# Token phases of six and eight rows behind the attention of a Swin block with experts, and a new order of work in each turn

**Profile.** How to read it: one execution, slowest core, us unless ns; L and a number is a source line. 1 busy time by engine, 2 the same in 40 slices (tenths; PEclk the granted TensorE clock), 3 DMA queues, 4 the chain that set the end, 5 groups by cost and what they waited for, 6 DMA issues and landing times. The chain is left out here.

```text
span 4163.7 us, 216337 instructions
## 1 busy us (share of the span) xinstructions
PE 4093.7 (98%) x85892; PEld 3300.2 (79%) x85892; DVE 3406.9 (82%) x8870; ACT 3297.8 (79%) x6268; POOL 2123.4 (51%) x2446
## 2 busy tenths in 40 slices
PE   5999999999999999999999999999999999999998
PEld 3788888888888888888888888888888888888876
DVE  6888888888888888888888888888888888888884
ACT  3787888788788878888887888788788878888885
POOL 1455455555555555554555455455555555554554
PEclk8999999999999999999999999999999999999999
DMA  2233223322332332233233223322322332233231
GB/s 65 59 61 74 59 58 69 68 58 60 74 61 58 65 72 58 59 72 64 58 62 74 59 58 69 67 58 60 74 60 58 65 71 58 59 72 63 58 64 38
DMA packets 315779, 262.63 MB, mean 63 GB/s; under 512 B 183531, under 2 KB 315499, under 8 KB 315724
## 3 DMA queue, kind: packets, MB, share of 16 engines
q1 hardware_dynamic: 312824, 260.22, 31.0%
q10 hardware_dynamic: 2900, 1.61, 0.2%
HBM read 41.12 MB, written 19.27 MB: 15 GB/s over the span
## 5 line engine op out<-in xcount | busy, mean ns | idle before, releaser
L686 ACT ACTIVATE hT<-mm,drop 128x392 f32<-128x392 f32 x1536 | 853.6, 587 | 431.6 <-PE mm L367 409.4
L486 PE MATMUL mm<-w2s,hT 128*64 128x96 f32 x24576 | 1084.2, 246 | 0.9 <-ACT hT L686 0.9
L486 PEld LDWEIGHTS mm<-w2s,hT 128*64 128x64 f32 x24576 | 1050.0, 137 | 20.5 <-ACT hT L686 1.6
L1033 POOL TENSOR_TENSOR yb<-yb,b2s 128x384 f32<-128x384 f32 x512 | 547.6, 1070 | 500.6 <-ACT yb L607 500.6
L795 DVE SCALAR_TENSOR_TENSOR prob<-ps_s,score_scale,bias 128x588 f32<-128x588 f32 x512 | 421.8, 824 | 247.8 <-PE ps_s L424 220.6
L1007 POOL TENSOR_TENSOR ve<-mv,eps 128x4 f32<-128x4 f32 x256 | 51.6, 202 | 1102.6 <-DVE mv L773 1102.6
L1041 POOL TENSOR_TENSOR yb<-yb,gate 128x384 f32<-128x384 f32 x512 | 421.7, 834 | 356.8 <-DVE gate L905 356.8
L367 PE MATMUL mm<-tT_high,w_high 97*128 97x392 f16 (+1 forms) x1792 | 517.5, 337 | 5.7 <-ACT hT L686 2.8
L367 PE MATMUL mm<-tT_high,w_low 97*128 97x392 f16 (+1 forms) x1792 | 506.6, 329 | 0.0
L367 PE MATMUL mm<-tT_low,w_high 97*128 97x392 f16 (+1 forms) x1792 | 506.3, 329 | 0.0
L816 DVE TENSOR_TENSOR prob<-prob,rowinv 128x588 f32<-128x588 f32 x512 | 483.9, 945 | 17.7
(11 more groups left out here) (125 smaller groups left out, 7969.2 us busy)
## 6 DMA issues: line engine op xcount, KB each, us to landing
vd<-v SPq DMA_DIRECT2D x512, 384.0 KB, 5.6
x_in<-in_x SPq DMA_DIRECT2D x384, 42.0 KB
xr<-in_x SPq DMA_DIRECT2D x384, 42.0 KB
out<-acc SPq DMA_DIRECT2D x384, 42.0 KB
x_in<-in_x SPq DMA_DIRECT2D x128, 21.0 KB
xr<-in_x SPq DMA_DIRECT2D x128, 21.0 KB
out<-acc SPq DMA_DIRECT2D x128, 21.0 KB
w1s<-in_w ACTq DMA_DIRECT2D x1, 576.0 KB
```

What stands on the lines that cost most here:

```text
L486: ins = nc.tensor.matmul(ps[lanes, t * C:(t + 1) * C], hT[:, e * EC + j, tokens], w2s[:, e * EC + j, :], start=(j == 0), stop=(j == EC - 1))
L686: nc.scalar.activation(hT[:, n, 0:T], mm[bank(f"up{n}")][:, 0:T], ACT.Gelu, scale=drop[:, 1:2]).then_inc(gelu_done, 1)
L1033: nc.gpsimd.tensor_tensor(yb[e][:, :, :], yb[e][:, :, :], b2s[:, e:e + 1, :].broadcast_to([LANES, TILES, C]), ALU.add).then_inc(biased_don ...
```

**Starting point.**

- median of 3 runs: 4165.8 us (4162.39 to 4167.24)
- profiled execution, its own time: 4165.57 us
- its span in the profile: 4163.7 us
- granted TensorE clock, mean: 0.993
- PE busy, of the span: 98%, 85892 matmul records
- PEld / DVE / ACT / POOL busy: 79% / 82% / 79% / 51%
- DMA: 63 GB/s, 262.63 MB

**Task.**

```python
def _L0_conv_ref(x, w_qkv, pos_emb, w_out, b_out):
    x = jnp.roll(x, shift=(-DISP, -DISP), axis=(1, 2))       # DISP = 3
    q, k, v = jnp.split(x @ w_qkv.T, 3, axis=-1)             # then cut into 7x7 windows
    dots = jnp.einsum('bhwid,bhwjd->bhwij', q, k) * scale
    dots = dots + pos_emb[rel[:, :, 0], rel[:, :, 1]] + mask
    out = jnp.einsum('bhwij,bhwjd->bhwid', softmax(dots), v)
    ...
    out = out @ w_out.T + b_out
    return jnp.roll(out, shift=(DISP, DISP), axis=(1, 2))

def _L0_ffn_ref(x, gate_w, gate_b, w1, b1, w2, b2):
    probs = softmax(einsum('bsd,de->bse', x, gate_w) + gate_b)
    masked = probs * (among the top 2 of 4)
    masked = masked / (sum(masked) + 1e-9)
    h = gelu(einsum('bsd,edh->ebsh', x, w1) + b1[:, None, None, :])
    y = einsum('ebsh,ehd->ebsd', h, w2) + b2[:, None, None, :]
    return einsum('bse,ebsd->bsd', masked, y)

x = x + _L0_conv_ref(_ln_c(x), ...)
t = x + _L0_ffn_ref(_ln_t(x), ...)
```

**Change tried.** Behind the attention the work is no longer cut by strip but by phase. Strips go in pairs: the even strip's phase has six image rows (3 tiles, 336 tokens) and the odd strip's phase the row left over and its own seven, eight rows (4 tiles, 448 tokens). Output projection, residual, second norm, gate, FFN up and down and the store go over `tiles(odd)` tiles; oT holds both strips of a pair. Loops go over two turns per pass. Loads and stores are cut to match, 3 transfers a strip on average for 4. The order in a turn and the ring of banks are new on every engine; by the three ways above TensorE changes 12 times a turn. Nine 128-wide products a turn (up5, k0, q0, up10, up11, up0 to up3) are issued as two column halves, where three were (up5, up6, q0). Not shown of the diff: the same slices `0:tiles(odd)` on the other engines, and their new orders.

```diff
-RING = (("k0", 3), ("k1", 3), ("q2", 3), ("k2", 3), ("turn0", 2), ("turn1", 2), ("up4", 0), ("pad1", 5), ("up5", 0),
...
+RING = (("pad0", 6), ("turn6", 1), ("T1", 3), ("turn7", 1), ("up4", 0), ("down0", 0), ("up5", 0), ("att3", 1),
+        ("k0", 3), ("q0", 3), ("down1", 0), ("k1", 3), ("up6", 0), ("q1", 3), ("up7", 0), ("turn0", 2), ("turn1",
+        2), ("up8", 0), ("turn2", 2), ("k2", 3), ("up9", 0), ("q2", 3), ("out", 1), ("down2", 0), ("v0", 3),
+        ("pad1", 6), ("turn3", 2), ("up10", 0), ("up11", 0), ("att0", 2), ("v1", 3), ("turn4", 2), ("turn5", 2),
+        ("T2", 1), ("down3", 0), ("up0", 1), ("v2", 3), ("up1", 1), ("v3", 3), ("up2", 1), ("up3", 1), ("att1", 2),
+        ("gate", 1), ("att2", 2))
 DEPTH = 6
+LOOP = 2
+PHASE = TP * (TILES - 1)
+def tiles(odd):
+    return TILES - 1 + odd % 2
...
-        oT = sb("oT", [128, CHUNKS, TOKENS])
+        oT = sb("oT", [128, CHUNKS, 2 * T + SLOT - SIDE])
...
-            for d in range(-DEPTH, 1):
-                turn(d)
-            with eng.Fori(1, STRIPS - DEPTH) as d:
-                turn(d)
+            for d in range(-DEPTH, LOOP):
+                turn(d, d % 2)
+            with eng.Fori(LOOP, STRIPS - DEPTH, 2) as d:
+                turn(d, LOOP)
+                turn(d + 1, LOOP + 1)
...
+            def phase_pieces(tile, dram, i, odd):
+                low, high = strip_rows(i)
+                even_rows, odd_rows = tile[0:SIDE, :, :], tile[SLOT:SLOT + SIDE, :, :]
+                if odd % 2 == 0:
+                    a = cut(dram, low, 6)
+                    return (even_rows[:, 0:3, :], a[:, 0:5:2, :]), (odd_rows[:, 0:3, :], a[:, 1:6:2, :])
+                a, b = cut(dram, low - 1, 5), cut(dram, high, 3)
+                return ((even_rows[:, 0:3, :], a[:, 0:5:2, :]), (odd_rows[:, 0:2, :], a[:, 1:4:2, :]),
+                        (even_rows[:, 3, :], b[:, 1, :]), (odd_rows[:, 2:4, :], b[:, 0:3:2, :]))
...
-            def out_project(i):
+            def out_project(i, odd):
...
-                for t in range(TILES):
+                for t in range(tiles(odd)):
                     for c in range(CHUNKS):
-                        for lanes, tokens in halves(t):
+                        for lanes, tokens in halves(t, PHASE * (odd % 2)):
...
-            def ffn_up(s, n, parts=1):
+            def ffn_up(s, odd, n, parts=1):
...
-                product(ps[:, 0:T], lambda h: w1_hl[h][:, n * 128:(n + 1) * 128],
-                        lambda h: tT[h][:, 0:T], parts).then_inc(up_filled, 1)
+                product(ps[:, 0:tiles(odd) * TP], lambda h: w1_hl[h][:, n * 128:(n + 1) * 128],
+                        lambda h: tT[h][:, 0:tiles(odd) * TP], parts).then_inc(up_filled, 1)
-            def ffn_down(s, e):
+            def ffn_down(s, odd, e):
...
-                for t in range(TILES):
+                for t in range(tiles(odd)):
...
-                if p == 0 and not first(i):
-                    dve.wait_ge(out_filled, i)
+                if p == 0 and not (isinstance(i, int) and i < 2):
+                    dve.wait_ge(out_filled, i - odd % 2)
```

More of the change, by code:

```diff
@@ L248, in turns, with phase_tiles, moved, moved_before @@
         def turns(eng, turn):
-            for d in range(-DEPTH, 1):
-                turn(d)
-            with eng.Fori(1, STRIPS - DEPTH) as d:
-                turn(d)
+            for d in range(-DEPTH, LOOP):
[3 more added lines that the diff above has]
+                turn(d + 1, LOOP + 1)
             for d in range(STRIPS - DEPTH, STRIPS):
-                turn(d)
+                turn(d, d % 2)
         def first(s):
             return isinstance(s, int) and s == 0
+        def phase_tiles(s, odd):
+            if isinstance(s, int):
+                return s // 2 * 7 + 3 + 4 * (odd % 2)
+            return (s >> 1) * 7 + 3 + 4 * (odd % 2)
+        def moved(s, odd):
+            return (s * 3 + 2 + odd % 2) * 16
+        def moved_before(s, odd):
+            return (s * 3 - odd % 2) * 16
         @block.sync
         def _(sp):
-            def rows(dram, i):
+            def strip_rows(i):
                 low = i * WS + SHIFT
@@ L271, in rows, with cut, strip_pieces @@
                         skip_runtime_bounds_check_because="it is a row of image i >> 3")
[L272 to L279, removed]
+                return low, high
+            def cut(dram, first_row, count):
+                return dram[bass.ds(first_row, count), :, :].rearrange("r c e -> c r e")
+            def strip_pieces(tile, dram, i, odd):
+                low, high = strip_rows(i)
+                even_rows, odd_rows = tile[0:SIDE, :, :], tile[SLOT:SLOT + SIDE, :, :]
+                if odd % 2 == 0:
+                    a = cut(dram, low, WS)
+                    return (even_rows[:, 0:4, :], a[:, 0:7:2, :]), (odd_rows[:, 0:3, :], a[:, 1:6:2, :])
+                a, b = cut(dram, low, 4), cut(dram, high, 3)
+                return ((even_rows[:, 0:2, :], a[:, 0:4:2, :]), (odd_rows[:, 0:2, :], a[:, 1:4:2, :]),
+                        (even_rows[:, 2:4, :], b[:, 0:3:2, :]), (odd_rows[:, 2, :], b[:, 1, :]))
+            def phase_pieces(tile, dram, i, odd):
+                low, high = strip_rows(i)
+                even_rows, odd_rows = tile[0:SIDE, :, :], tile[SLOT:SLOT + SIDE, :, :]
+                if odd % 2 == 0:
+                    a = cut(dram, low, 6)
[3 more added lines that the diff above has]
+                        (even_rows[:, 3, :], b[:, 1, :]), (odd_rows[:, 2:4, :], b[:, 0:3:2, :]))
             def spread_values():
@@ L301, in _, with load_x @@
                     sp.dma_start(posr[at:at + WS, :].rearrange("p (r c) -> p r c", c=WS), near).then_inc(consts_in, 16)
-            def load_x(s):
-                a, b = rows(x, s)
+            def load_x(s, odd):
                 if first(s):
@@ L308, in load_x, with load_residual @@
                     sp.wait_ge(xhat_done, s)
-                move(pieces(x_in, a, b), x_loaded, True)
-            def load_residual(s):
-                a, b = rows(x, s)
+                move(strip_pieces(x_in, x, s, odd), x_loaded, True)
+            def load_residual(s, odd):
                 if first(s):
@@ L324, in value_blocks, with store, turn @@
                 spread_values()
-            def store(s):
-                a, b = rows(out, s)
+            def store(s, odd):
                 sp.wait_ge(acc_done, (s + 1) * E)
-                move(pieces(acc, a, b), stored, False)
-            def turn(d):
+                move(phase_pieces(acc, out, s, odd), stored, False)
+            def turn(d, odd):
+                if valid(d + 4):
+                    load_x(d + 4, odd + 4)
                 if valid(d + 2):
                     value_blocks(d + 2)
-                    load_residual(d + 2)
-                if valid(d + 4):
-                    load_x(d + 4)
+                    load_residual(d + 2, odd + 2)
                 if valid(d):
-                    store(d)
+                    store(d, odd)
             turns(sp, turn)
-            sp.wait_ge(stored, STRIPS * 4 * 16)
+            sp.wait_ge(stored, STRIPS * 3 * 16)
         @block.tensor
@@ L368, in product, with halves @@
                 return ins
-            def halves(t):
-                return [(slice(SLOT * n, SLOT * n + SLOT), slice(t * TP + SIDE * n, t * TP + SIDE * n + SLOT))
+            def halves(t, start=0):
+                at = start + t * TP
+                return [(slice(SLOT * n, SLOT * n + SLOT), slice(at + SIDE * n, at + SIDE * n + SLOT))
                         for n in range(2)]
@@ L388, in first_norm, with second_norm @@
                 transpose_tiles(take(s, "T1"), xhat, rolls).then_inc(T1_filled, 1)
-            def second_norm(s):
+            def second_norm(s, odd):
                 pe.wait_ge(that_done, s + 1)
-                transpose_tiles(take(s, "T2"), that, flat).then_inc(T2_filled, 1)
+                ps = take(s, "T2")
+                for t in range(tiles(odd)):
+                    ins = nc.tensor.transpose(ps[0:C, t * TP:t * TP + LANES], that[:, t, :], flat[:, :])
+                ins.then_inc(T2_filled, 1)
             def keys(s, c, parts=1):
@@ L461, in out_project, with gate_scores @@
                 ins.then_inc(out_filled, 1)
-            def gate_scores(s):
+            def gate_scores(s, odd):
                 ps = take(s, "gate")
                 pe.wait_ge(tT_done, s + 1)
-                for t in range(TILES):
+                for t in range(tiles(odd)):
                     for a, b in ((0, 0), (0, 1), (1, 0)):
@@ L504, in _, with turn @@
             pe.wait_ge(bias_built, 1)
-            def turn(d):
-                if valid(d + 3):
-                    keys(d + 3, 0)
-                    keys(d + 3, 1)
-                    queries(d + 3, 2)
-                    keys(d + 3, 2)
+            def turn(d, odd):
+                if valid(d + 2):
+                    scores(d + 2, 2)
+                if valid(d + 1):
+                    turn_probs(d + 1, 6)
```

(174 more changed lines are left out.)

296 lines of the change are left out of this document (109 added, 187 removed), and 5 rows, old and new, of the table RING.

**Effect.** Run time went up by 3.6%.

The changed kernel takes 4314.95 us (median of 4 runs, 4303.40 to 4319.90) against 4166.02 us (median of 4 too): 1.0355 times as long, 95% interval 1.0333 to 1.0377. The profiled execution took 4303.4 us, its mean granted clock is 0.953 (before 0.993).

What follows compares the result with a forecast made beforehand. TensorE was taken to bound the kernel; 1.5 us less a turn over 128 turns, 193 us, gave 3973 us if TensorE stays full. With 19 us of new waits the forecast was 3990 us, range 3955 to 4060 us.

Steps and rivals of the forecast that it cites:

- What TensorE no longer does comes off the end, as long as the others keep up: Whole kernel: TensorE, busy all 652 us of a steady stretch, bounds it, so work removed there shortens the total time.
- the mode changes: TensorE's turn: three fewer changes of mode at about 0.09 us each give 0.27 us a turn.
- small waits for other engines: TensorE: small new waits from unequal turns, estimated at 0.15 us a turn or 19 us.
- The removed work: 1.5 us a turn, 193 us: TensorE's down products and output projection save 1.24 us, mode changes 0.27 us; together 1.5 us a turn, 193 us.
- the 3973 us of the sum: Whole kernel: time after taking off 193 us over 128 turns, if TensorE stays full.
- the splits of 128-wide products into column halves are free: TensorE's up products: they keep 392 columns on average, and splitting them into halves costs nothing.
- Given back: turns become unequal: Short turns: some 2 us below the 30.2 us mean, VectorE at 26 us has little room; 19 us of TensorE waits.
- The way to the other side: Each turn: new order makes TensorE wait for softmax or PSUM copies, for example 2 us, 4229 us; slower has chance 0.05.
- Its threshold: Each turn: it would take over 1.5 us of TensorE waiting to make the change slower.

**Why the prediction was wrong.**

The kernel got 149 us slower (4315 us for 4166, 1.0355 times), where 3990 us had been forecast, with a chance of 93% for faster and 5% for slower. The main cause is the loop of two turns a pass on TensorE: its body is fetched anew in every pass. At each of the 59 branches back to the head of the loop TensorE stands idle for 185.8 / 59 = 3.15 us, and then runs at 1.2 GHz for up to some 9 us. With nothing changed but TensorE's loop at 20 turns a pass, 5 branches, the same work took 4120.8 us instead of 4315; at 4 turns a pass, 29 branches, 4205.1 us. And the old kernel with two turns a pass, and no other change, took 4776.5 us instead of 4166.

**"What TensorE no longer does comes off the end, as long as the others keep up": this step failed.** The others kept up (in the changed kernel no row of TensorE's waits names an engine or a transfer between 200 and 3950 us), and still nothing came off. The forecast took the work that goes, the mode changes and small waits for other engines into its sum, and put the fetching of the program at nothing, without a reason; it measured 5.9 us a pass, as worked out below. The diff had the line: the loop's step went from 1 to 2. The page of before had the sign as well: 43 packets on the instruction queue in 4164 us, so its loop of one turn ran without any fetching. Afterwards the queue shows it between 200 and 4000 us (first the kernel before, where it has no row, then after):

```profile
q1 hardware_dynamic: 290657, 242.35, 31.7%
```

```profile
q1 hardware_dynamic: 273093, 231.22, 30.2%
q8 instruction: 687, 11.26, 1.3%
```

11.26 MB / 687 is 16.4 KB a packet, and some 12 packets a pass. By the Trainium skill ("Runtime: NRT & Kernel Launch", Instruction fetch mechanics) TensorE's instruction memory holds 2048 instructions, is refilled in blocks of 16 KiB, and a taken branch to a block that it does not hold stalls until that block has come. With each record counted as one instruction, the body before has at least 2 x 671 = 1342 matmuls and weight loads, and the body after 2622, and the trace agrees: the body below that number is never fetched again and doesn't stall, the one above it is and does, in packets of that size. Where between 1342 and 2622 the limit lies no run shows. The same section says that a branch stalls when its target is outside a window of two such blocks; here the loop of one turn, longer than two blocks by its records, moved no instructions in 3800 us, so a body of that length is held and used again, and the measurement decides.

**The removed work: 1.5 us a turn, 193 us, was right in size.** Two undisturbed turns of the changed work last 60.5 us. The long one is 2629.31 - 2598.15 = 31.16 us, from the kernel with TensorE's loop at 20 turns a pass. The short one is put together from two runs: 18.89 us in that kernel, from the first scores at 2629.31 to the up product at 2648.20, and 10.44 us in the changed kernel, from the same product at 2025.75 to the next turn's scores at 2036.19, together 29.33 us. The four rows, the first two and the last two of one kernel each:

```profile
2598.15 0.75 PE L466 MATMUL ps_s<-k,q 32*64 32x49 f32 x48
2629.31 0.75 PE L466 MATMUL ps_s<-k,q 32*64 32x49 f32 x48
...
2025.75 0.31 PE L404 MATMUL mm<-tT_high,w_low 97*64 97x336 f16 x2
2036.19 0.76 PE L465 MATMUL ps_s<-k,q 32*64 32x49 f32 x48
```

Forecast were 2 x 30.2. A pass takes 66.4 us, so a branch costs 5.9 us: 3.15 us of idleness and 2.75 us by the lower clock (3.92 us in the pass that begins at 2002.94). 59 x 5.9 = 348 us, and 4315 - 348 = 3967 us, an estimate, against the 3973 us of the sum before its 19 us for waits; no kernel was run in which the whole of it is gained. The best one measured, 4120.8 us, is 45 us below the kernel before. That the splits of 128-wide products into column halves are free held too: in the changed kernel products of 392 columns follow each other at 0.17 us, split or whole. Of the part due to the mode changes, 35 us, the new order alone, with strips of seven rows and one turn a pass on every engine, showed 27 us (4138.4 us).

**The clock had no term.** It was 0.993 before and was taken as given. In the changed kernel it falls to 0.50 behind a branch with 3.38 us of idleness, and with 5 branches instead of 59 its mean went from 0.953 to 0.983; with the new order alone and no waits at branches it was 0.998, on TensorE work at least as dense (14156 records in 652 us for 12900). So it was not the density of the work that lowered it. By the Trainium skill ("TensorE: Matmul & The Clock Gate", Part 1) the half rate is the default and activity releases it; the trace agrees: the wait is followed by 0.50 and 0.56, then 1.00.

**"Given back: turns become unequal", 19 us for VectorE in short turns: the idea held, engine and size did not.** A short turn was said to be some 2 us below the mean of 30.2, so about 28 us; it measured 29.33 us, 0.9 us below the mean, since the two kinds of turn differ by 1.83 us in all. In the changed kernel the waits are nil, as each pass's idleness lets the others catch up. Take the branches away and they come up: with TensorE's loop at 20 turns a pass it waited 62.5 us for ScalarE's copy of the values, at one product of the short turns. Of the 154 us between 4120.8 and the estimate of 3967, five branches are 30 us, these waits 62.5, those for the GELU 14.2 and further waits that end for no engine 11; the remaining 36 us fit the low clock after some of these waits, which no run isolates. What bound was not VectorE's load but SyncE's queue: the transfers that free the values' tile stood behind the long phase's store. With the store issued one turn later, behind them, those waits went, and longer ones came through GpSimd's sum and the residual: that kernel took 4250.8 us, and 4804.3 us with the load of x behind those transfers too.

**The way to the other side** that was named, 2 us of waiting a turn for softmax or PSUM copies, was not the one that came: the new order alone made TensorE wait for nothing. Its threshold was right: over 1.5 us a turn turns the change into a loss, and the branch costs 5.9 / 2 = 2.95 us a turn.

**What to carry to other kernels.**

When a change lengthens the body of a loop, count the instructions of the engine with the most of them and look at the instruction queue of the page: a tight loop without packets there has something to lose. Price a branch back into a body that isn't held by its idle time and by the clock afterwards, and pay it rarely: many turns a pass cost here far less than two. A wait that goes can uncover the next one, so the gain of removing it is read from the run, not from the row: 5.9 us a branch in the trace were 3.5 to 3.7 us in the time.

**What the runs showed of the hardware.**

- A branch back into TensorE's body of two turns (at least 2622 matmuls and weight loads) cost 2.9 to 3.5 us of idleness in the changed kernel, and 3.2 to 4.4 us with the loop at 20 turns a pass. In the kernel before with two turns a pass it cost 2.8 us on average and a second wait of 3.2 us behind it. A branch back into a body of one turn (1342 by the same count) cost none.
- Straight on through a body of 20 turns TensorE kept its pace with instructions arriving all the time (692 packets, 11.34 MB in the span): fetching in sequence cost little, the jump did. Single waits of up to 0.9 us that end for no engine remained inside the body.
- Idle times of 3 us at the branches were followed by a granted clock of 0.50 for up to about 9 us, and idle times of 1.2 to 2.4 us in part too: the wait of 1.87 us at 2650.38 is followed by products of 0.53 us at 2651.91, where 0.33 us is the rule.
